# Gathers of the outputs issued by GpSimd, reciprocals before the normalisation, and a new order of loads in a fused attention kernel

**Profile.** One profiled execution on the slowest core, in us unless ns is written; L12 is line 12 of the kernel. 1 busy time (PEld: TensorE's weight loads), 2 busy tenths in 40 slices (PEclk: granted clock), 3 DMA queues, 4 the chain that ended last, 5 costly groups with the idle time before them and its releaser, 6 DMA issues.

```text
span 5049.1 us, 66199 instructions
## 1 busy us (share of the span) xinstructions
PE 4650.1 (92%) x24484; PEld 1878.1 (37%) x24484; DVE 3031.1 (60%) x7970; ACT 2308.9 (46%) x3011; POOL 968.6 (19%) x831
## 2 busy tenths in 40 slices
PE   6899999889998999999899988899889999999999
PEld 2333333333333333343444433333333333333333
DVE  5777776556777777666466675455534455545554
ACT  3455554456664444434455554444443333333332
POOL 0111111101110111111111111111113343333333
PEclk9999999999999999999999999999999999999999
DMA  1111111121121110001211211111120000000000
GB/s 57 37 44 58 48 41 44 35 78 64 58 65 52 35 39 32 31 30 44 70 63 59 68 62 49 37 37 34 39 76 21 10 3 13 13 13 13 1 13 9
DMA packets 152306, 201.55 MB, mean 40 GB/s; under 512 B 18993, under 2 KB 102321, under 8 KB 150706
## 3 DMA queue, kind: packets, MB, share of 16 engines
q1 hardware_dynamic: 151986, 197.31, 11.7%
HBM read 128.86 MB, written 68.42 MB: 39 GB/s over the span
## 4 chain that ended last, share of the span: by engine, by line
PE 59%; issue 18%; DVE 15%; ACT 4%; DMA 3%; POOL 1%; SPq 0%; DVEq 0%; POOLq 0%; ACTq 0%
PE psO L720 8%; PE small L649 7%; PE small L656 6%; PE psT L695 5%; PE psT L925 5%; PE psS L677 4%; DVE nmb L1169 4%; PE psT L778 3%; PE psT L649 2%; PE psT L885 2%; PE psO L940 2%; PE psT L895 2%; PE psT L940 2%; DVE nmb L1166 2%; DVE xn L1146 2%
## 5 line engine op out<-in xcount | busy, mean ns | idle before, releaser
L989 ACT ACTIVATE probs<-psT 128x1024 f32<-128x1024 f32 (+3 forms) x1280 | 1160.3, 961 | 1262.3 <-PE psT L695 1091.0
L1169 DVE TENSOR_REDUCE nmb<-psS 128x1 bf16<-128x512 f32 x1024 | 649.2, 685 | 279.2 <-PE psS L677 279.1
L1166 DVE CUSTOM_DVE_ANT_0 out<-psS,pens_sb 128x512 f32<-128x512 f32 x1024 | 665.7, 686 | 242.3 <-issue 241.1
L695 PE MATMUL psT<-low 32*128 32x512 f32 (+3 forms) x5120 | 750.0, 604 | 27.9 <-ACT probs L989 24.5
L677 PE MATMUL psS<-out 32*128 32x512 bf16 (+3 forms) x2560 | 592.6, 376 | 104.2 <-DVE nmb L1166 49.9
L720 PE MATMUL psO<-probs,V 128*32 128x512 f32 (+3 forms) x5120 | 658.1, 586 | 28.2 <-DVE probs L1178 26.6
L1352 DVE TENSOR_REDUCE parts<-psS 128x2 bf16<-128x1024 f32 x256 | 315.0, 1230 | 531.1 <-PE psS L912 531.1
L1095 ACT ACTIVATE probs<-psT 128x1024 f32<-128x1024 f32 x256 | 262.2, 1024 | 524.8 <-PE psT L928 524.8
L677 PEld LDWEIGHTS psS<-out 32*128 32x128 bf16 x2560 | 148.5, 91 | 800.8 <-issue 439.2
L778 PE MATMUL psT<-out,W 128*128 128x512 f32 x768 | 382.8, 620 | 0.4
L1019 ACT ACTIVATE low<-small,vec 128x256 f32<-128x256 f32 (+1 forms) x464 | 262.3, 618 | 231.7 <-PE small L649 231.7
(11 more groups left out here) (177 smaller groups left out, 5659.1 us busy)
## 6 DMA issues: line engine op xcount, KB each, us to landing
o_mid<-out SPq DMA_DIRECT2D x160, 256.0 KB, 2.0
oN<-o_mid SPq DMA_DIRECT2D x160, 128.0 KB
oN<-r_mid SPq DMA_DIRECT2D x80, 256.0 KB
x_mid<-xe SPq DMA_DIRECT2D x40, 512.0 KB, 2.9
xw<-x_mid SPq DMA_DIRECT2D x36, 512.0 KB, 4.1
xe<-x_mid SPq DMA_DIRECT2D x36, 512.0 KB, 5.0
cT<-ctxT SPq DMA_DIRECT2D x20, 512.0 KB, 7.5
W<-wm SPq DMA_DIRECT2D x6, 1024.0 KB, 7.8
```

The lines of the kernel that those rows point to most:

```text
L695: last = nc.tensor.matmul(psT[j][:, q0:S], Kf[rows_of(j), q, a, c, kt * P:(kt + 1) * P], Qf[rows_of(j), q, a, c, q0:S], start=True, stop=p ...
L989: nc.scalar.activation(probs[:, i % 2, two, q0:S], psT_all[:, two, q0:S], ACT.Exp, scale=float(DH) ** -0.5)\
L1166: nc.vector.tensor_tensor_reduce(junk[:, e, 0:n], psS[e][:, 0:n], penalty, 1.0, -3.0e38, ALU.add, ALU.max, at).then_inc(sem[f"s_read{e}"], 1)
L1169: nc.vector.tensor_reduce(at, psS[e][:, 0:n], AX, ALU.max).then_inc(sem[f"s_read{e}"], 1)
```

**Old kernel.**

| what | value |
|---|---|
| measured time | 5056.27 us (5054.94 to 5061.84) |
| profiled execution's own time, and its span | 5050.86 us, 5049.1 us |
| TensorE busy | 4650.1 us, 92% of the span |
| VectorE, ScalarE, GpSimd busy | 60%, 46%, 19% |
| granted TensorE clock, mean of the span | 0.980 of full speed |
| DMA, one dynamic queue | 11.7% of 16 engines |
| TensorE idle before `small<-Wo,oN`, most of it ended by the scaling on GpSimd | 67.3 us, of which 50.9 |
| issue to landing, median: sums, r_mid, cT, Wqkv | 2.1, 2.7, 7.5, 9.4 us |

**Task.**

```python
# five attention stages over B=8 batches of S=512 tokens, D=256, H=16 heads of 16
def attention(xq, xkv, wq, wk, wv, wo, mask):
    q, k, v = heads(xq @ wq), heads(xkv @ wk), heads(xkv @ wv)
    scores = where(mask, -inf, q @ k.T / sqrt(16))
    return merge(softmax(scores) @ v) @ wo

# stage 0: layer 0 (keys from ctx, masked), then MLP
x = x + attention(ln(x), ln(ctx), ..., mask0);  x = x + mlp(ln(x))
# stage 1: layer 1, cross attention (keys from ctx, no mask)
x = x + attention(ln(x), ctx, ...)
# stage 2: layer 1, self attention (masked), then MLP
x = x + attention(ln(x), ln(x), ..., mask1);    x = x + mlp(ln(x))
# stage 3: layer 2, self attention (causal)
x = x + attention(ln(x), ln(x), ..., causal)
# stage 4: layer 2, cross attention (keys from ctx), then MLP
x = x + attention(ln(x), ctx, ...);             x = x + mlp(ln(x))
# tail: layer 3, RMS norm, 16 heads of 64, keys from ctx
return x + attention_64(rms(x), ctx, ...)
```

**Modification.** GpSimd waits for the stores of the outputs and for the end of the previous body's small jobs, and issues the four gathers at the start of its body. SyncE issues only the sums. VectorE takes the reciprocals at slot 5 ahead of the normalisation of `nxt`, which is at the same slot. Where `prev` belongs to a stage with an MLP (0, 2, 4), SyncE issues the store and the spread of the reciprocals before the loads of the next context and of the next stage's QKV weights. At the start, the first unit's x is the first large load, followed by Wqkv, the context and the masks; Wo, W1 and W2 follow, and TensorE waits for W1 and W2 one body later.

```diff
--- before.py
+++ after.py
@@ -504,16 +504,12 @@
                 sp.wait_ge(sem["o_out"], count("o_out", u, g + 1))
                 sp.dma_start(o_mid[u.parity, g], oT[:, g % 2, :]).then_inc(sem[f"o_stored{g % 2}"], 16)
 
-            def gather_outputs(u):
+            def gather_sums(u):
 
                 for k in range(2):
                     sp.wait_ge(sem[f"o_stored{k}"], count(f"o_stored{k}", u, 32))
                 strips = o_mid[u.parity].rearrange("g (j r) n -> g j r n", j=4)
                 sp.dma_start(sums[:], strips[:, :, DH, :].rearrange("g j (q n) -> g j q n", n=DL)).then_inc(sem["sums_in"], 16)
-                for c in range(C):
-                    for a in range(2):
-                        g = 2 * c + a
-                        sp.dma_start(oC[DL * a:DL * (a + 1), c, :], strips[g, :, 0:DH, :]).then_inc(sem["o_in"], 16)
 
             def spread_recips(u):
 
@@ -546,6 +542,8 @@
                     if positive(n := count("normed", nxt, 0)):
                         sp.wait_ge(sem["normed"], n)
                     sp.dma_start(xw[:], src).then_inc(sem["x_in"], 16)
+                    if cur is None:
+                        sp.dma_start(Wqkv[:], wa[0, :, 0:N_QKV]).then_inc(qkv_in, 16)
                 if prev is not None:
                     src = tokens(at_row(x if prev.s == 0 else x_mid, prev))
 
@@ -569,14 +567,17 @@
                     keys = at_row(ctxT, nxt).rearrange("(c p) n -> p c n", p=P)
                 if prev is not None:
                     store_outputs(prev, G - 1)
-                    gather_outputs(prev)
+                    gather_sums(prev)
+                late = prev is not None and prev.s in MLP
+                if late:
+                    spread_recips(prev)
                 if cur is not None and (new_keys or new_stage):
                     wait_taken(sp, place, "cur", "v3")
                 if new_stage:
                     sp.dma_start(Wqkv[:], wa[nxt.s, :, 0:N_QKV]).then_inc(qkv_in, 16)
                 if new_keys:
                     sp.dma_start(cT[:], keys).then_inc(sem["ctx_in"], 16)
-                if prev is not None:
+                if prev is not None and not late:
                     spread_recips(prev)
                 if cur is not None:
                     store_outputs(cur, 0)
@@ -593,12 +594,12 @@
 
             for dst, src in ((vec[:], vecs), (ident[:], eye), (trif[:, 0], tri), (trif[:, 1], triT)):
                 sp.dma_start(dst, src).then_inc(consts_in, 16)
-            sp.dma_start(Wqkv[:], wa[0, :, 0:N_QKV]).then_inc(qkv_in, 16)
-            sp.dma_start(Wo[:], wa[0, :, N_QKV:]).then_inc(wo_in, 16)
-            sp.dma_start(W1[:], wm1[0]).then_inc(wm_in, 16)
-            sp.dma_start(W2[:], wm2[0]).then_inc(wm_in, 16)
             for n, _ in enumerate(walk(sp, body)):
                 s, kind = divmod(n - 1, 3)
+                if n == 0:
+                    sp.dma_start(Wo[:], wa[0, :, N_QKV:]).then_inc(wo_in, 16)
+                    sp.dma_start(W1[:], wm1[0]).then_inc(wm_in, 16)
+                    sp.dma_start(W2[:], wm2[0]).then_inc(wm_in, 16)
                 if n >= 1 and s < 5 and kind == 0:
 
 
@@ -943,9 +944,10 @@
 
             pe.wait_ge(consts_in, 16 * 4)
             pe.wait_ge(consts_set, 3)
-            pe.wait_ge(wm_in, 32)
             for n, _ in enumerate(walk(pe, body)):
                 s, kind = divmod(n - 1, 3)
+                if n == 1:
+                    pe.wait_ge(wm_in, 32)
                 if n >= 1 and s in (1, 3) and kind == 2:
 
                     pe.wait_ge(wm_in, 32 * ((s + 1) // 2 + 1))
@@ -1244,6 +1246,8 @@
             def between(place, slot, prev, nxt):
 
                 mlp = place.body.mlp
+                if prev is not None and slot == RECIP_AT:
+                    reciprocals(prev)
                 if nxt is not None:
                     if slot in X_STATS:
                         if slot == X_STATS[0]:
@@ -1264,8 +1268,6 @@
                         normalise(0, cw, cn, halves(0))
                     if slot == C_NORMALISE[mlp][1]:
                         normalise(0, cw, cn, halves(1)).then_inc(sem["normed"], 1)
-                if prev is not None and slot == RECIP_AT:
-                    reciprocals(prev)
                 if mlp:
                     if slot == MLP_STATS[0]:
 
@@ -1433,6 +1435,17 @@
                 nc.gpsimd.tensor_tensor(var[:, 1 + c, :], mhalf[:], mhalf[:], ALU.mult)
                 nc.gpsimd.tensor_copy(Qb[:, u.parity, :, c, :], Qf[:, u.parity, :, c, :]).then_inc(sem["q_low"], 1)
 
+            def gather_outputs(place, u):
+                for k in range(2):
+                    pool.wait_ge(sem[f"o_stored{k}"], count(f"o_stored{k}", u, 32))
+
+                pool.wait_ge(small_read, place.start() + 1)
+                strips = o_mid[u.parity].rearrange("g (j r) n -> g j r n", j=4)
+                for c in range(C):
+                    for a in range(2):
+                        g = 2 * c + a
+                        nc.gpsimd.dma_start(oC[DL * a:DL * (a + 1), c, :], strips[g, :, 0:DH, :]).then_inc(sem["o_in"], 16)
+
             def scale(u):
 
                 pool.wait_ge(sem["o_in"], count("o_in", u, 64))
@@ -1440,6 +1453,8 @@
                 nc.gpsimd.tensor_tensor(oC, oC, rB, ALU.mult).then_inc(sem["o_scaled"], 1)
 
             def body(place, prev, cur, nxt):
+                if prev is not None:
+                    gather_outputs(place, prev)
                 if nxt is not None:
                     rsqrt(nxt, 1)
                 if prev is not None:
```

**Forecast.** The prediction took TensorE, busy 92% of the span, to set the pace. Its terms -8 - 28 - 16 + 8 + 18 = -26 us gave 5030 us, with a range of 4998 to 5062 us.

**Effect.** New time over old: 0.9951, so close to no change.

The changed kernel took 5035.61 us (median of six runs, 5028.86 to 5044.7) against 5061.67 us for the kernel before in the same rounds: ratio 0.9951, 95% interval 0.9938 to 0.9964. That is 25 us less, somewhere from 18 to 31 us. The granted TensorE clock, as a mean over the runs, went from 0.978 to 0.976 of full speed.

A forecast was written before the change was run, and what follows sets the result against it.

The forecast's parts named there:

- The waits for the scaling: TensorE's waits for scaled outputs: nearly all 28.3 us go in the last attention stage, -16 of 22.6 us in other stages.
- The step that named the reason: Last attention stage: reciprocal ahead of a 2.69 us normalisation, store and spread without context load in front; scaling about 4.5 us earlier.
- What is given back: Normalisation pushed about 1 us in most of 40 units, half lost, plus 0.54 us reciprocal partly hidden: +18 us.
- the prediction's way to the slower side: GpSimd over 1 us per gather, VectorE stalls some 3 us in 40 units: about 5120 us; slower by over 0.2%: 0.16.
- Start-up: Program start: with first tokens loaded before the weights, VectorE's 8.71 us idle wait goes; counted as -8 us.
- Stage changes: At two stage changes QKV weights load behind the spread, some 8 us later; first projection waits perhaps 4 us each: +8 us.

**Why the prediction was right in its sum and wrong in two of its steps.**

**The main cause.** The change won 25 us (ratio 0.9951, interval 0.9938 to 0.9964) because TensorE hardly waits for the scaled outputs any more: the 50.9 us that the profile puts down to the scaling went to none, and one wait of 3.2 us of this kind is left under another name. Two parts do this together. With the gathers back on SyncE, right behind the sums, 25.8 us of these waits remained and the kernel took 5047.36 us. With the reciprocals back behind the normalisation 19.9 us remained and it took 5068.62 us, no gain at all. In the last attention stage the scaling started 16.3 us after the read of the sums before, and 12.8 us in the changed kernel. Early reciprocals save 2.6 us of that. Gathers off the queue that carries the small store of the reciprocals save 2.0 us of its landing (4.98 to 2.96 us). With the context load in front of the store as well, landing took 4.83 us in spite of the moved gathers.

**The waits for the scaling: -28 and -16 predicted.** Right, and a little low for the rest: 28.3 us went in the last attention stage and 22.6 us elsewhere. But the scaling was expected about 4.5 us earlier there and came 3.5 us earlier. Waits of about 4.7 us went all the same, since TensorE itself reached the product with Wo later: 16.5 us after the read of the sums in place of 14.1 us (medians of eight units). About a microsecond of each of these waits was thus not won, but spent earlier, in longer waits for the normalised tokens and at the low clock. The step that named the reason was half wrong. It gave the credit for the shorter store and spread to the context load moved behind them. With that load back in front, the kernel took 5030.75 us (ratio 0.9938, interval 0.9921 to 0.9955), no slower than the full change; 5.5 us of waits returned and 5.2 us at the stage changes went. The prediction treated the gathers on GpSimd as pure cost. They were about half of the gain: with the gathers back on SyncE right behind the sums the kernel took 5047.36 us.

**What is given back: +18 predicted.** This term was mis-sized, at half of what it measured. The prediction had the gathers push the normalisation back by about 1 us in most units, added a part of the reciprocal's 0.54 us, and took half of the push as lost. The push came out much as said: over 38 units, from 170 to 3850 us, the normalisation ended 6.10 us after the statistics of the tokens in the changed kernel and 5.12 us after them before, 0.98 us more. But TensorE lost all of it: its waits for the normalised tokens grew by 36.6 us, from 41.3 to 77.9, which is 0.96 us in each unit. The same held in two other kernels. With the gathers back on SyncE the normalisation ended 0.26 us later than before the change, and these waits were about 10 us longer. With the root ahead of the gathers it ended 1.35 us later, and they were 52 us longer.

A gather costs GpSimd 0.63 us, near SyncE's 0.56, so the root started 1.06 us later against the statistics. VectorE's waits for it over the program were 12.6 us in place of 1.5. The normalisation itself did not become longer over the whole program: its 160 tiles took 94.4 us before and 95.5 us in the changed kernel. It can, however, and that shows in the kernel in which the root goes first and the gathers after it. There the 160 tiles took 123.1 us and the time was 5077.21 us, slower than the kernel before. The longer waits for the normalised tokens are 15.5 of the 25.6 us by which TensorE waited longer there than in the changed kernel, and the clock cost some 16 us on top. So the prediction's way to the slower side was near, but it lay in the place of the gathers, not in the cost of each.

The Trainium skill, page "SBUF — State Buffer", section "Who interferes with whom", says that VectorE's two-port modes, which `tensor_scalar` can enter, and GpSimd share one pair of ports as an exclusive lock. The trace agrees in that a tile of the normalisation, a `tensor_scalar`, took 0.40 us with GpSimd idle and 0.81 us beside GpSimd's computing, mostly the bias addition (medians of the changed kernel). Wholly beside the issuing of gathers it took 0.67 us (mean of 40 tiles in the kernel with the root first).

**The clock was left out.** Each wait of TensorE of over 2 us (13 before, 15 in the changed kernel, from 170 to 3850 us) is met or followed by some microseconds at half clock, and some shorter waits are too (0.57 from 3362 to 3366 us in the changed kernel, behind a wait of 1.96 us; 8 matrix products then took 1.94 us in place of 1.06). The two traces have 40 and 46 stretches at half clock in all, so waits of this length explain only a part of them. Over the runs the mean granted clock fell from 0.978 to 0.976, which costs about 11 us at this span. The waits fell by 31.6 us, and 31.6 - 11 is 21 us, inside the measured 18 to 31. That the prediction's sum was met is luck in part. The clock's 11 us and the 19 us more that were given back were balanced by 7 us more of waits for the scaling, by 3 us less at the stage changes, and by waits that it did not count: for the masked probabilities (26.6 to 19.0 us) and others (6 us). Why the waits for the masked probabilities fell stays open.

**Start-up: -8 predicted.** Mis-sized a little: VectorE's first work began 8.5 us earlier (15.38 to 6.84 us), but the first maxima only 6.2 us earlier, since the masks then end a wait of ScalarE. On its own it could not be measured: the kernel before with this part alone took 5061.17 us (ratio 0.9999, interval 0.9989 to 1.0009).

**Stage changes: +8 predicted.** The waits for the QKV weights were 1.6 and 3.6 us, 5.2 us together.

**What to carry to other kernels.**

Look for a small DMA on which a chain hangs behind bulk transfers in its queue. Here it helped to move these to another engine's queue and to start them before it; issued after the spread, they landed last and the kernel took 5123.68 us. When two changes act on one chain, put each back alone: here either left 20 to 26 us of the 50.9 us of waits, and without the early reciprocals the moved gathers cost more than they won. A delay in front of the engine that sets the pace was not half hidden but lost in full, with the low clock behind the longer waits. Before an engine is given DMAs to issue, look at what its neighbour does in those microseconds.

**What the runs showed of the hardware.**

- The store of the reciprocals (32 KB) let the spread be issued 1.46 us later with nothing else in flight. It was 2.96 us with gathers in flight from GpSimd's queue (some 345 KB beside the store) and 4.98 us with them in front of it in the same queue (some 410 KB), though all were issued before the store. The profile calls GpSimd's queue software_dynamic and SyncE's hardware_dynamic, and whether the kind of queue matters was not separated. The Trainium skill, page "DMA: Bandwidth & Descriptors", section "Issuing engines are not separate DMA queues", says that starting DMAs from several engines saves only the time of issuing. This case differs: the issuing was over in both kernels, and the landing was 2.0 us shorter.
- A gather of 128 KB costs 0.63 us on GpSimd and 0.56 us on SyncE. Those from GpSimd landed 3.5 us after issue, in the median.
- Across eight kernels the span is about 4580 us (4577 to 4585) plus TensorE's waits up to 3850 us plus (1 - granted clock) x span.
- A tile of the normalisation (128x256, f32) took 0.40 us on VectorE with GpSimd idle and 0.81 us beside GpSimd's computing.
